# A graph layer's sorts and gathers: early maxima started a level sooner, early one-hots moved to ScalarE, lane steps of the large sort interleaved with the small one

### What does this kernel compute?

```
def reference(x, src, dst, fc_w, fc_b, wm):                      # x: 6250 x 256, src, dst: 100000
    h = jax.nn.relu(x[dst] @ fc_w + fc_b)
    aggregated = jnp.maximum(jax.ops.segment_max(h, src, num_segments=6250), 0.0)
    y = jnp.concatenate([x, aggregated], axis=1) @ wm
    return _layernorm(x + y, axis=-1)                            # eps 1e-5
```

### What was edited?

- Early rounds: the count of rounds due grows from level 10 on (before: from level 11 on), after 4 steps (before 8), by 1.6 a step (before 1.5).
- The early one-hots (five sets of 25 rounds) are made by ACT, as relu(1 - |iota - node|), at the end of ACT's part of each level; before, DVE made them by comparison. PE counts a set one level later than before, and the node rows of the early part are worked out ahead of level 17 (before: level 16).
- Lane steps of the large sort are also issued between the steps of the small one.
- The last group of h rows and the last group of early maxima are stored in two pieces; the parts of the bias are made with fewer steps, and PE waits for them only at the first product; the loads of `src` and `dst` are waited for ahead of most of x.

```diff
-E_FIRST_STEPS = 8
-E_PER_STEP = 1.5
+LANE_EVERY = 3
+E_FIRST_STEPS = 4
+E_PER_STEP = 1.6
...
-        E_COUNT_AFTER = list(range(E_ROUNDS // E_HOT))
+        E_HOT_AFTER = list(range(E_ROUNDS // E_HOT))
+        E_COUNT_AFTER = [n + 1 for n in E_HOT_AFTER]
...
@@ sync: stores of h rows (the early maxima's likewise)
-                sp.wait_ge(s_h, 2 + HG * (g + 1))
-                for part in PARTS:
-                    sp.dma_start(h_tiles[part, g * HG:(g + 1) * HG, :], hg[g % H_SETS][part, :, :]).then_inc(s_h_st[g % H_SETS], 16)
+                for a, e in ((0, 3), (3, HG)) if g == GROUPS - 1 else ((0, HG),):
+                    sp.wait_ge(s_h, 2 + HG * g + e)
+                    for part in PARTS:
+                        sp.dma_start(h_tiles[part, g * HG + a:g * HG + e, :], hg[g % H_SETS][part, a:e, :]).then_inc(s_h_st[g % H_SETS], 16)
...
@@ tensor
-                if k == LOGN - 1:
+                if k == LOGN:
                     pe.wait_ge(s_consts, 32)
                     pe.wait_ge(s_e_cnt, 2)
                     pe.matmul(e_off_ps, tri, incl[:, NT - 1:NT], start=True, stop=True).then_inc(s_e_off, 1)
...
@@ scalar
+            def e_one_hots(c):
+                if c == 0:
+                    act.wait_ge(s_consts, 32)
+                    act.wait_ge(s_e_dec, E_DECODED)
+                else:
+                    act.wait_ge(s_e_hot_free, c)
+                for n in range(E_HOT):
+                    r = c * E_HOT + n
+                    act.activation(e_hot_p[:, n, :], cst[:, C_IOTA:C_IOTA + P], ACT.Abs, bias=e_minus_p[:, r:r + 1])
+                    ins = act.activation(e_hot_i[:, n, :], cst[:, C_IOTA:C_IOTA + NT], ACT.Abs, bias=e_minus_i[:, r:r + 1])
+                ins.then_inc(s_e_apart, 1)
+                act.wait_ge(s_e_apart, c + 1)
+                act.activation(e_hot_p, e_hot_p, ACT.Relu, bias=ones[:, 0:1], scale=-1.0)
+                act.activation(e_hot_i, e_hot_i, ACT.Relu, bias=ones[:, 0:1], scale=-1.0).then_inc(s_e_hot, 1)
...
                 act.copy(upper_half, bp[:, half(1)]).then_inc(s_up, 1)
+                if k - LOGW - 1 in E_HOT_AFTER:
+                    e_one_hots(E_HOT_AFTER.index(k - LOGW - 1))
...
@@ vector: the small sort
+            def fill(n):
+                for _ in range(n):
+                    if lane_k < LOGW - 1 or lane_k == LOGW - 1 and lane_e == lane_k - 1:
+                        lane_step()
...
                 for e in range(n - 2, -1, -1):
                     e_apart(1 << e)
-                for _ in range(LANE_TURNED):
-                    lane_step()
+                    if e % LANE_EVERY == 1:
+                        fill(1)
+                fill(LANE_TURNED)
...
                 for e in range(E_LOG - 2, -1, -1):
                     e_apart(1 << e)
+                    if e % LANE_EVERY == 1:
+                        fill(1)
                 if k < 2 * E_LOG:
-                    for _ in range(LANE_BACK):
-                        lane_step()
+                    fill(LANE_BACK)
...
-            while lane_k < LOGW - 1:
-                lane_step()
-            lane_step()
+            fill(LOGW * LOGW)
...
@@ vector: levels 10 to 17
-                    if k - LOGW - 1 in E_COUNT_AFTER:
-                        e_one_hots(E_COUNT_AFTER.index(k - LOGW - 1))
-                    if k == LOGN - 1:
+                    if k == LOGN:
                         early_node_rows()
...
-                    if k > LOGW:
-                        e_due += E_PER_STEP * len(run)
-                        early_rounds(max(0, int(e_due) - e_round))
+                    e_due += E_PER_STEP * len(run)
+                    early_rounds(max(0, int(e_due) - e_round))
```

More of the change, by code:

```diff
@@ L119, in build @@
         bias_next = sb("bias_next", [BIAS_K, D], BF16)
-        bias_last = sb("bias_last", [BIAS_K, D], BF16)
         bias_parts = sb("bias_parts", [BIAS_K, D], BF16)
@@ L145, in build @@
         e_node_t = sb("e_node_t", [P, E_ROUNDS], F32)
-        e_node_p = sb("e_node_p", [P, E_ROUNDS], BF16)
-        e_node_i = sb("e_node_i", [P, E_ROUNDS], BF16)
+        e_minus_p = sb("e_minus_p", [P, E_ROUNDS], F32)
+        e_minus_i = sb("e_minus_i", [P, E_ROUNDS], F32)
         e_last = sb("e_last", [P, 2], I32)
@@ L202, in build @@
         e_back_ps = bp[:, 0:P]
-        e_iota_ps = xt_ps[:, 0, 0:P]
         e_cnt_ps = mm_ps[:, 0, 0:NT]
@@ L229, in build @@
         s_e_hot = sem("early_onehots_ready")
+        s_e_apart = sem("early_distances_ready")
         s_e_hot_free = sem("early_onehots_free")
@@ L324, in e_turned_held @@
             return (e_turned_end[k] - E_SETUP) % 2
+        H_STORED = [32 * len(range(q, GROUPS, H_SETS)) + 32 * ((GROUPS - 1) % H_SETS == q) for q in range(H_SETS)]
+        E_STORED = [16 * len(range(q, E_ROUNDS // E_GROUP, E_SETS)) + 16 * ((E_ROUNDS // E_GROUP - 1) % E_SETS == q)
+                    for q in range(E_SETS)]
         E_HELD = e_lane_held(2 * E_LOG)
@@ L328, in build @@
         e_hot_i = hot_i[:, :, :, :].rearrange("p a b c -> p (a b) c")[:, 0:E_HOT, :]
-        E_COUNT_AFTER = list(range(E_ROUNDS // E_HOT))
+        E_HOT_AFTER = list(range(E_ROUNDS // E_HOT))
+        E_COUNT_AFTER = [n + 1 for n in E_HOT_AFTER]
+        E_DECODED = 13
         run_end = {LOGW: LOGW - 1}
@@ L375, in _ @@
                 sp.dma_start(src_in[part, E_COLS:EC], src_rows[part, E_COLS:EC]).then_inc(s_src, 16)
+            sp.wait_ge(s_src, 32)
+            sp.wait_ge(s_dst, 32)
             load_x(1)
@@ L388, in _ @@
             for g in range(GROUPS):
-                sp.wait_ge(s_h, 2 + HG * (g + 1))
-                for part in PARTS:
-                    sp.dma_start(h_tiles[part, g * HG:(g + 1) * HG, :], hg[g % H_SETS][part, :, :]).then_inc(s_h_st[g % H_SETS], 16)
+                for a, e in ((0, 3), (3, HG)) if g == GROUPS - 1 else ((0, HG),):
+                    sp.wait_ge(s_h, 2 + HG * g + e)
+                    for part in PARTS:
+                        sp.dma_start(h_tiles[part, g * HG + a:g * HG + e, :], hg[g % H_SETS][part, a:e, :]).then_inc(s_h_st[g % H_SETS], 16)
             for g in range(E_ROUNDS // E_GROUP):
[L395 to L398, removed]
+                for a, e in ((0, 3), (3, E_GROUP)) if g == E_ROUNDS // E_GROUP - 1 else ((0, E_GROUP),):
+                    t0, slot = g * E_GROUP, g % E_SETS * E_GROUP
+                    sp.wait_ge(s_e_acc, t0 + e)
+                    sp.dma_start(early_rounds_of[:, t0 + a:t0 + e, :], runmax[:, slot + a:slot + e, :]).then_inc(s_e_tab[g % E_SETS], 16)
             sp.dma_start(h_dram[NODES:NODES + P, :], runmax[:, (E_ROUNDS - 1) % E_SLOTS, :]).then_inc(s_e_ext, 16)
@@ L454, in _ @@
             for s in range(H_SETS):
-                sp.wait_ge(s_h_st[s], 32 * (GROUPS // H_SETS))
+                sp.wait_ge(s_h_st[s], H_STORED[s])
         @block.gpsimd
@@ L460, in _ @@
             pool.memset(bias[:, :], 0.0).then_inc(s_bias_zero, 1)
-            pool.memset(bias_parts[:, :], 0.0).then_inc(s_bias_step, 1)
             pool.memset(ones_b[:, :], 1.0).then_inc(s_bias_step, 1)
@@ L464, in _ @@
             pool.tensor_copy(bias_head[:, :], bias[:, :]).then_inc(s_bias_step, 1)
+            pool.wait_ge(s_bias_step, 2)
+            pool.tensor_tensor(bias_rest, bias[:, :], bias_head[:, :], ALU.subtract).then_inc(s_bias_step, 1)
             pool.wait_ge(s_bias_step, 3)
-            pool.tensor_tensor(bias_rest, bias[:, :], bias_head[:, :], ALU.subtract).then_inc(s_bias_step, 1)
+            pool.tensor_copy(bias_next[:, :], bias_rest).then_inc(s_bias_step, 1)
             pool.wait_ge(s_bias_step, 4)
-            pool.tensor_copy(bias_next[:, :], bias_rest).then_inc(s_bias_step, 1)
+            pool.tensor_tensor(bias_rest, bias_rest, bias_next[:, :], ALU.subtract).then_inc(s_bias_step, 1)
             pool.wait_ge(s_bias_step, 5)
-            pool.tensor_tensor(bias_rest, bias_rest, bias_next[:, :], ALU.subtract).then_inc(s_bias_step, 1)
+            pool.tensor_copy(bias_parts[64:96, :], bias_rest[64:96, :]).then_inc(s_bias_step, 1)
             pool.wait_ge(s_bias_step, 6)
[L472 to L477, removed]
             pool.wait_ge(s_ident, 16)
@@ L491, in _ @@
             for s in range(H_SETS):
-                pool.wait_ge(s_h_st[s], 32 * (GROUPS // H_SETS))
+                pool.wait_ge(s_h_st[s], H_STORED[s])
             pool.wait_ge(s_e_dec, 1)
@@ L502, in _ @@
             for q in range(E_SETS):
-                pool.wait_ge(s_e_tab[q], 16 * len(range(q, E_ROUNDS // E_GROUP, E_SETS)))
+                pool.wait_ge(s_e_tab[q], E_STORED[q])
             pool.wait_ge(s_e_zero, 16)
@@ L560, in h_products @@
                     pe.matmul(mm_ps[0:NP, t % 2, 0:D], xt[:, t % 2, c, 0:NP], w_cat[:, c, 0:D], start=(c == 0), stop=False)
+                if t == 0:
+                    pe.wait_ge(s_bias, 2)
+                    pe.wait_ge(s_bias_step, 6)
                 pe.matmul(mm_ps[0:NP, t % 2, 0:D], ones_b[:, :], bias_parts[:, :], start=False, stop=True).then_inc(s_mm, 1)
```

(16 more changed lines are left out.)

### What does the profiler show before the change?

The page is one execution under the profiler, slowest core; times in us unless marked ns, Lnnn a source line. Parts: engine busy times, 40 slices in busy tenths (PEclk is TensorE's granted clock), DMA queues, the critical chain, the costliest instruction groups (busy, mean ns, idle before and its releaser), DMA issues. The chain is left out here.

```text
span 1333.8 us, 10382 instructions
## 1 busy us (share of the span) xinstructions
PE 340.1 (25%) x1872; PEld 227.0 (17%) x1872; DVE 847.1 (64%) x1936; ACT 155.4 (12%) x467; POOL 871.8 (65%) x906
## 2 busy tenths in 40 slices
PE   4861211110411122211221122112211221122486
PEld 3751101100300011101110111011101110011354
DVE  7999999999403545554555555554655555546586
ACT  3531100000100000000000000000000000000155
POOL 1027566551677777777777777777777777777572
PEclk9985555555555555555555555555555555555699
DMA  9433344443535666666666666666666666666355
GB/s 231 134 97 91 121 159 155 147 140 121 172 104 168 220 204 225 207 221 201 226 211 219 210 220 203 223 210 217 210 218 214 214 212 215 215 211 212 126 179 155
DMA packets 85707, 248.06 MB, mean 186 GB/s; under 512 B 19274, under 2 KB 27188, under 8 KB 85684
## 3 DMA queue, kind: packets, MB, share of 16 engines
q0 software_dynamic: 42592, 116.32, 31.1%
q1 hardware_dynamic: 42778, 131.09, 27.0%
q10 hardware_dynamic: 314, 0.40, 0.1%
HBM read 131.19 MB, written 116.55 MB: 186 GB/s over the span
## 5 line engine op out<-in xcount | busy, mean ns | idle before, releaser
L518 POOL DMA_INDIRECT ring<-h_rows,nbr_now x660 | 633.8, 960 | 201.0 <-issue 194.9
L1239 DVE SCALAR_TENSOR_TENSOR runmax<-runmax,same_now,ring 128x256 f32<-128x256 f32 x660 | 321.2, 487 | 412.8 <-DMA ring<-h_rows,nbr_now 395.5
L498 POOL DMA_INDIRECT ring<-h_rows,e_sorted x125 | 134.6, 1077 | 99.0 <-DVE runmax L1046 46.2
L678 PE MATMUL tp<-hot_i,hot_p 128*128 128x50 bf16 x660 | 35.5, 219 | 604.3 <-DVE hot_i L1216 604.3
L678 PEld LDWEIGHTS tp<-hot_i,hot_p 128*128 128x128 bf16 x660 | 29.5, 119 | 635.0 <-DVE hot_i L1216 635.0
L868 DVE TENSOR_TENSOR base<-base 128x256 f32<-128x256 f32 (+7 forms) x329 | 123.8, 376 | 6.2
L869 DVE TENSOR_TENSOR base<-base 128x256 f32<-128x256 f32 (+7 forms) x329 | 121.4, 369 | 0.0
L655 PE MATMUL mm_ps<-w_cat,xt 128*125 128x256 f32 x200 | 103.5, 672 | 23.0 <-ACT xt L565 23.0
L1214 DVE TENSOR_TENSOR hot_p<-bp,node_p 128x1920 bf16<-128x1920 f32 x44 | 94.7, 2153 | 6.4 <-issue 5.8
L565 ACT COPY xt<-xt_ps 128x250 f32<-128x250 f32 x150 | 55.2, 368 | 364.2 <-PE xt_ps L542 311.0
L507 POOL DMA_INDIRECT agg<-early_running_max,e_node_at x50 | 47.5, 950 | 49.4 <-DMA early_running_max<-runmax 34.4
(11 more groups left out here) (168 smaller groups left out, 479.5 us busy)
## 6 DMA issues: line engine op xcount, KB each, us to landing
running_max<-runmax SPq DMA_DIRECT2D x132, 512.0 KB
running_max<-runmax SPq DMA_DIRECT2D x44, 384.0 KB, 3.3
early_running_max<-runmax SPq DMA_DIRECT2D x25, 640.0 KB, 3.0
ring<-h_rows,nbr_now POOLq DMA_INDIRECT x660, 3.1
x_again<-in_x SPq DMA_DIRECT2D x50, 125.0 KB
agg<-in_x SPq DMA_DIRECT2D x10, 560.0 KB
h_rows<-runmax SPq DMA_DIRECT2D x10, 560.0 KB
out_y<-base SPq DMA_DIRECT2D x10, 560.0 KB
```

The lines of the kernel that those rows point to most:

```text
L498: pool.indirect_dma_start(ring[:, r % E_SLOTS, :], None, h_dram[0:NODES, :], bass.IndirectOffsetOnAxis(ap=e_nbr[:, r:r + 1], axis=0)).then ...
L518: pool.indirect_dma_start(ring[:, h * HR + r, :], None, h_dram, bass.IndirectOffsetOnAxis(ap=nbr_now[:, h, r:r + 1], axis=0)).then_inc(s_r ...
L678: ins = pe.matmul(cnt_ps, hot_p[:, h, r, :], hot_i[:, h, r, :], start=False, stop=False, skip_group_check=True)
L1239: dve.scalar_tensor_tensor(out=runmax[:, slot, :], in0=runmax[:, slot - 1 if slot else 2 * HR - 1, :], scalar=same_now[:, h, r:r + 1], in1 ...
```

### How fast was the old version?

| what | value |
|---|---|
| median of 3 runs | 1337.89 us (1337.79 to 1338.86) |
| profiled execution | 1335.72 us, span 1333.8 us |
| busy over the span | POOL 871.8 us (65%), DVE 847.1 (64%), PE 340.1 (25%), ACT 155.4 (12%) |
| 16 to 69 us (small sort from level 8 on) | DVE 46.0 of 53 us, PE 46.6 |
| 106 to 345 us (levels 10 to 17) | DVE 223.2 of 239 us, POOL 127.0, ACT 22.3 |
| 345 to 400 us | DVE 12.1 of 55 us, POOL 41.6 |
| 400 to 1233 us (660 rounds) | POOL 632.5 of 833 us, DVE 448.8 |

### What happened to the run time?

Faster: a run takes 2.3% less time than it did.

The kernel after takes 1308.82 us (median of 4 runs, 1305.4 to 1309.6), the kernel before 1337.84 us beside it: a ratio of 0.9774, 95% interval 0.9755 to 0.9792. The profiled execution of the kernel after took 1309.6 us, its span is 1307.8 us (before: 1333.8). The two profiled executions so lie 26.1 us apart and not 29.0, mainly because the 660 gathers took 2.4 us longer in the second; in the six traces of this text they take 833.6 to 839.7 us, so times are compared by the medians.

The account below looks back on a forecast made before the run. DVE nearly full through the sorts, then POOL in order, were taken to bound it; the 50 gathers' start sums 317 - 24.6 + 7 + 9 + 7 + 3 = 318.4 us against 340.65, 22 us earlier: 1316 us, range 1303 to 1331.

Parts of the forecast that it names:

- The direction and the mechanism: At the tail: POOL, in order, sets the end, time moves with its last gathers' start; faster by over 0.2%, chance 0.86.
- 7 us more for DVE ahead of level 17: On DVE before level 17: some 16 early rounds that followed it come ahead, about +7 us.
- The step that was wrong: In levels with one-hots: ACT needs 17 us a set and is a few microseconds late in some levels, +7 us.
- A second term: Ahead of POOL's 50 gathers: they can start some 3 us, the node rows, after level 17 begins, +3 us.
- the 24.6 of the sum: On DVE before level 17: five one-hot sets leave, 5 x (3.48 + 1.45) = 24.6 us less.
- The term for the interleaved lane steps: In the small sort and first early round: later keys and first gathered rows make DVE wait, both waits about +9 us.
- The strongest way to slower: On ACT: 50 small activations at 0.45 us each make a set 27 us, every level waits 10 us or more; about 1352 us.

### Why was the prediction right, and where its terms were off?

**The direction and the mechanism were right.** The prediction said that POOL, in order, sets the end: 50 gathers of early maxima, then 660 gathers without a pause, so the time moves as the start of the 50 moves. In the traces this start moved from 340.65 to 310.03 us, the 660 began at 373.68 us for 403.40 (29.7 us sooner), and the median fell by 29.0 us, from 1337.84 to 1308.82 us; 1316 us were forecast, with a range of 1303 to 1331. In four kernels with parts of the change, too, the time moved as this start did, within 1.3 us.

**The main cause of the gain** is that the 50 gathers no longer wait for the last early round (a step of the running maximum of the small sorted part) at the end of the large sort, and now overlap the sort's last level and the decoding. The schedule of the early rounds alone, with every one-hot still on DVE, took off 24.1 us (1341.13 to 1316.99 us on one chip), and started the 50 gathers at 316.31 us though DVE reached level 17 7.1 us later. The second cause is DVE's time: the one-hots on ACT, with the old schedule and the smaller pieces of the change, took off 17.1 us. Together, without the interleaved lane steps, they took off 38.5 us. The forecast had 7 us more for DVE ahead of level 17 from the early rounds that moved there; with the schedule alone it was 7.1 us.

**The step that was wrong: ACT, with the one-hots, would be "a few microseconds late in some levels, +7 us" for DVE.** The length of a set was right (17 us, estimated without its working; 17.2 us measured), and ACT is indeed busy right up to its next work in the sort (the signs of a half of the keys): in the first such level this starts at 143.53 us, the instant the set ends. But DVE doesn't feel it. DVE's timeline of the kernel after, at that level's end:

```profile
144.59 0.42 DVE L896 TENSOR_TENSOR base<-base 128x256 f32<-128x256 f32 x1
144.92 2.68 DVE L1065 SCALAR_TENSOR_TENSOR runmax<-runmax,e_same,ring 128x256 f32<-128x256 f32 x5
147.52 0.42 DVE L895 TENSOR_TENSOR base<-tp,base 128x256 f32<-128x256 f32 x1
```

Five early rounds, 2.68 us, stand between the sort's last step of the level and the first step that needs what ACT and PE prepare, and ten more earlier in the level; no wait is shown before that step. So DVE has 21.1 us of work from the level's first step to it (126.45 to 147.52). The prediction weighed ACT's set against ACT's own idle time and left out that the moved rounds are cover for DVE. With the one-hots on ACT and the old schedule, which has only one round in this level, DVE had 14.4 us of work up to the same step and then waited 4.48 us for ACT. In the kernel after, DVE's waits for ACT in the levels with one-hots come to 0.64 us, so this term was 6.4 us too large.

**A second term was counted wrongly.** The sum set out from DVE's start of level 17 and added 3 us for the node rows. But that start already had them in it: they took 2.7 us ahead of level 16 before (278.41 to 281.13 us), and 2.7 us ahead of level 17 after (306.56 to 309.29). The 50 gathers started 0.74 us after level 17 did, so this term was 2.3 us too large. In all, the start of the 50 gathers was forecast 8.4 us too late (318.4 for 310.03 us). The ACT term (6.4 us), the node rows (2.3) and two waits of DVE for ACT that stood in levels 10 and 11 before and went (1.55 and 0.37), and 317 for 316.66 us make 10.9 us. The other way, the five sets of one-hots took DVE 23.8 us from start to next step, not the 24.6 of the sum, since instructions overlap: 0.8 us. About 1.7 us are not accounted for.

**The term for the interleaved lane steps was right in sum, +9 us, by luck in its parts.** The prediction had about 5 us of wait for the small sort's keys and 5 us for the first gathered rows (wanted at 109, there at 114 us), and no gain. Measured were 6.41 and 7.72 us, 14.1 together; but the interleaved steps also closed gaps between DVE's steps, which the prediction had at nothing, so that level 10 started only 1.3 us later than before (102.25 for 100.93 us): 1.3 + 7.7 = 9.0 us. That this part of the change costs time was shown: without it, and with all else, the 50 gathers started 8.7 us sooner and the kernel took 1302.68 us, a ratio to before of 0.9712 (0.9695 to 0.9729) where the whole change has 0.9774 (0.9755 to 0.9792), and the wait for rows was gone. Alone on the kernel before, the interleaving made no difference clear of the interval (ratio 1.001, 0.9999 to 1.002): the first gather is 14 us late there as well, but no early round is due so soon. Its cost comes from meeting the earlier rounds.

**The strongest way to slower didn't come**: a kernel of 1352 us asked for 0.45 us for each small activation on ACT, 0.9 us a pair, and a pair starts every 0.52 us. (By the prediction's own sum, five waits of 10 us in place of the +7 would have given about 1359 us.)

**What now holds the 50 gathers** is the node rows: the last early round ends at 296.4 us, the node rows at 309.25 us, since PE counts each set of one-hots a level later than before and DVE works out the node rows ahead of level 17, not 16. Before, POOL's 50 gathers started 3.2 us after the last early round's end, so at most some 10 us lie there, an estimate; what it would give to have the counts sooner was not tried.

### What carries over to other kernels?

When an in-order queue sets the end, look for what its next item waits for, not for how busy the engines are: early rounds that lay at the end of the sort held up 62.75 us of gathers, and moving them, with no work removed, took 24.1 us off the kernel. Work spread into an earlier phase delays what that phase delivers: before it is moved, check when the first user of that delivery will want it, after all other parts of the change (here 8.7 us went, most of it because rows came 14 us later just as they were wanted earlier). And an off-path engine that is late costs only what the engine behind it has no other work for.

### What did the runs show of the hardware?

- A short DVE step that waits for the step just before it starts later than an independent one would, and an independent step in between closes that gap. DVE's timeline of the kernel after, in the small sort: behind the two instructions of a step, an independent lane step starts 0.13 us after the second (64.64 to 64.77), a dependent step 0.26 us after it (66.24 to 66.50):

```profile
64.50 0.23 DVE L895 TENSOR_TENSOR base<-base 128x64 f32<-128x64 f32 x1
64.64 0.22 DVE L896 TENSOR_TENSOR base<-base 128x64 f32<-128x64 f32 x1
64.77 0.55 DVE L895 TENSOR_TENSOR base<-base 128x384 f32<-128x384 f32 x1
...
66.10 0.23 DVE L895 TENSOR_TENSOR base<-base 128x64 f32<-128x64 f32 x1
66.24 0.22 DVE L896 TENSOR_TENSOR base<-base 128x64 f32<-128x64 f32 x1
66.50 0.23 DVE L895 TENSOR_TENSOR base<-base 128x64 f32<-128x64 f32 x1
```

  Up to level 10 the interleaving saved 5.6 us: level 10 starts 0.8 us later than in the same kernel without it, though 6.41 us of a new wait stand before it. 0.5 us of that are shorter waits for ACT (4.29 us in the small sort for 4.80); 18 more lane steps stand between steps of the small sort, and if each closes two gaps of 0.13 us, they give 4.7 us, an estimate. The Trainium skill, "VectorE: DVE Perf Modes", section "The DRAIN you can't avoid", says of eight copies in a row that a semaphore after each costs nothing extra; of these short steps the trace shows that one that waits for the step before it starts 0.13 us later than one that does not, and for them the measurement decides.
- ACT overlaps its small activations: a pair of 0.39 and 0.32 us starts every 0.52 us. Abs and Relu brought no table load: both kernels show two in all, 1283 ns each. The Trainium skill, "ScalarE: Activation LUTs", section "Table sets: the hidden batching unit", says that cheap functions such as relu, copy, identity and abs are in every table set; the trace agrees.
- Storing the last group in two pieces brings what waits for it closer. From ACT's last h rows to POOL's first gather it took 4.6 us before (87.99 to 92.58) and 3.3 us after (103.02 to 106.28); the other runs agree, 4.6 us in the two without the split and 3.3 us in the two with it. DVE waits for these rows in the kernel after, so this piece is worth about 1.3 us there, an estimate.
- The other small pieces gave nothing that the trace shows: DVE's first wait of the small sort for ACT is 3.17 us (2.81 before), and where the loads of the bias stand ahead of those of `dst`, DVE has a new wait of 0.81 us for `dst`.
